# A gated cross-attention block in fp32 on one core: four stretches of one TensorE tiling in a pair's period, and a ring of four feed-forward chunks

### Which function is being tuned?

```python
# x, ctx: (8, 256, 128); 16 heads of 64; 128 memory keys and values beside the 256 of the context
q = (layernorm(x) @ wq + wq_b) ; k = concat(ctx @ wk + wk_b, mk) ; v = concat(ctx @ wv + wv_b, mv)
attn = softmax(q @ k.T / sqrt(64))                  # per batch and head, 256 x 384
x = x + tanh(g_xattn) * ((attn @ v) @ wo + wo_b)

t = layernorm(x)                                     # 8 experts of 176 features, the best 2 of a token
scores = softmax(t @ gate_w.T) ; combine = top-2 of scores, normalised, times 2.5
g = silu(t @ w_gate[e]) * (t @ w_up[e])
y = sum_e combine[:, e] * (g @ w_down[e])
x = x + tanh(g_ffn) * (y + (silu(t @ sw_gate) * (t @ sw_up)) @ sw_down)   # shared part: 352 features
```

### What does the change do?

In a pair's period the order on TensorE changes from S0 S1 M0 A0 (P) M1 S2 M2 M3 A1 A2 V N Q (O) K to S0 S1 M0 M1 A0 A1 A2 (P) M2 M3 S2 V N Q (O) K, where S, K and Q belong to one pair or the next, and A to the pair before. The second maximum piece goes to the first double bank instead of the second. The lists of the other engines follow. In the feed-forward part the ring gets a fourth buffer, in the room of the second half of the values, and the down product, the copy of the output and the result come one chunk later.

```diff
@@ -51,6 +51,7 @@
 OSLOT = 6
 RSLOT = 2
 RECIPS = 8
+RING = 4
 ROUTE_OPS = 15
 ROUTE_STEPS = 6
...
 PE_TURN = {"c": [(8, -4.14)], "w": [(8 * NBLK, -4.035), (8 * NBLK, -4.03)], "b": [(8 * NBLK, -2.02)], "x": [(8, -2.14)],
-           "Q": [(1, -1.28)], "K": [(1, -1.08)], "V": [(1, -1.34)],
-           "M": [(1, -0.82), (1, -0.65), (1, -0.54), (1, -0.52)], "N": [(1, -0.3)],
-           "S": [(1, 0.0), (1, 0.09), (1, 0.37)], "A": [(1, 1.2), (1, 1.52), (1, 1.6)],
-           "P": [(2, 2.29)], "O": [(4, 8.86)], "Z": [(8, 14.86)], "L": [(8, 17.86)], "G": [(8, 18.86)]}
+           "Q": [(1, -1.26)], "K": [(1, -1.08)], "V": [(1, -1.32)],
+           "M": [(1, -0.82), (1, -0.8), (1, -0.45), (1, -0.43)], "N": [(1, -0.27)],
+           "S": [(1, 0.0), (1, 0.09), (1, 0.59)], "A": [(1, 1.22), (1, 1.3), (1, 1.38)],
+           "P": [(2, 2.47)], "O": [(4, 8.86)], "Z": [(8, 14.86)], "L": [(8, 17.86)], "G": [(8, 18.86)]}
-            "Q": [(1, -1.2)], "K": [(1, -1.0)], "N": [(1, -0.25)], "E": [(1, 0.09), (1, 0.19), (1, 0.46)], "T": [(1, 1.69)],
-            "H": [(4, 6.35), (4, 6.42), (4, 7.32), (4, 7.4)], "Y": [(8, 8.93)], "L": [(8, 17.93)], "X": [(8, 19.1)]}
+            "Q": [(1, -1.18)], "K": [(1, -1.0)], "N": [(1, -0.22)], "E": [(1, 0.09), (1, 0.19), (1, 0.68)], "T": [(1, 1.48)],
+            "H": [(4, 6.6), (4, 6.95), (4, 7.6), (4, 7.95)], "Y": [(8, 8.93)], "L": [(8, 17.93)], "X": [(8, 19.1)]}
...
-            "u": [(8 * NBLK, -3.9)], "x": [(8, -1.98)], "Q": [(1, -1.14)], "K": [(1, -0.93)], "V": [(1, -1.27)],
-            "M": [(1, -0.8), (1, -0.62), (1, -0.52), (1, -0.42)],
-            "R": [(4, 4.7), (4, 4.8), (4, 4.95), (4, 5.0), (4, 5.13), (4, 5.31), (4, 5.7), (4, 5.82)], "Y": [(8, 12.98)],
-            "X": [(8, 14.98)], "N": [(8, 15.3)], "G": [(8, 15.8)],
-            "L": [(8, 18.04)], "H": [(8, 18.97), (8, 19.3), (8, 19.69), (8, 19.8), (8, 19.96), (8, 20.31)]}
+            "u": [(8 * NBLK, -3.9)], "x": [(8, -1.98)], "Q": [(1, -1.14)], "K": [(1, -0.93)], "V": [(1, -1.24)],
+            "M": [(1, -0.8), (1, -0.7), (1, -0.44), (1, -0.34)],
+            "R": [(4, 4.93), (4, 4.98), (4, 5.03), (4, 5.15), (4, 5.4), (4, 5.45), (4, 5.5), (4, 5.93)], "Y": [(8, 12.98)],
+            "X": [(8, 14.98)], "N": [(8, 15.45)], "G": [(8, 15.97)],
+            "L": [(8, 18.04)], "H": [(8, 18.97), (8, 19.42), (8, 19.5), (8, 19.95), (8, 20.42), (8, 20.5)]}
...
-             "W": [(1, -1.45)], "D": [(1, 0.38), (1, 0.66)], "C": [(4, 6.22), (4, 6.3), (4, 7.05), (4, 7.15)],
-             "B": [(4, 6.92), (4, 7.0), (4, 7.95), (4, 8.05)], "R": [(8, 16.1)], "U": [(8, 16.2), (8, 16.2), (8, 16.2), (8, 16.2)]}
+             "W": [(1, -1.45)], "D": [(1, 0.57), (1, 0.8)], "C": [(4, 6.36), (4, 6.46), (4, 7.3), (4, 7.43)],
+             "B": [(4, 7.06), (4, 7.19), (4, 8.06), (4, 8.19)], "R": [(8, 16.1)], "U": [(8, 16.2), (8, 16.2), (8, 16.2), (8, 16.2)]}
...
-FPE_TURN = {"G": 0.0, "U": 0.3, "P": -0.8, "R": 0.9, "D": 3.6, "Z": 17.5}
-FACT_TURN = {"L": 0.35, "A": 1.5, "Y": 17.0}
-FDVE_TURN = {"F": -6.0, "C": 0.2, "H": 0.68, "N": 4.0, "X": 17.9}
+FPE_TURN = {"G": 0.0, "U": 0.3, "P": -0.8, "R": 0.9, "D": 4.6, "Z": 18.5}
+FACT_TURN = {"L": 0.35, "A": 1.5, "Y": 18.0}
+FDVE_TURN = {"F": -6.0, "C": 0.2, "H": 0.68, "N": 4.0, "X": 18.9}
...
-            ("V", 0): -0.6, ("Q", 1): -0.32}
+            ("V", 0): -0.6}
...
-        hid = ffn_work[:, 2 * BLK:5 * BLK].rearrange("p (s t) -> p s t", s=3)
+        hid = [ffn_work[:, k * BLK:(k + 1) * BLK] for k in (2, 3, 4)] + [v_sb[:, 1, :, :].rearrange("p c n -> p (c n)")[:, 0:BLK]]
         yT = ffn_work[:, 5 * BLK:6 * BLK]
         res = ffn_work[:, 6 * BLK:7 * BLK]
-        hid_parts = (qk[:, :, :].rearrange("p a b -> p (a b)")[:, 0:6 * BLK]
-                     .rearrange("p (s r t) -> p s r t", s=3, r=2))
+        hid_parts = (qk[:, :, :].rearrange("p a b -> p (a b)")[:, 0:2 * RING * BLK]
+                     .rearrange("p (s r t) -> p s r t", s=RING, r=2))
...
-        S_DOUBLE, M_DOUBLE = (0, 1, 0), (2, 1, 2, 1)
+        S_DOUBLE, M_DOUBLE = (0, 1, 0), (2, 0, 2, 1)
...
@@ -669,7 +669,7 @@
                     if n % NJ == 0:
                         after(pe, ffn["y_sb"], n // NJ - 1)
                     for k, (wpart, hs) in enumerate(((0, 0), (1, 0), (0, 1))):
-                        ins = nc.tensor.matmul(bank_d[:, :], wd_parts[wpart][:, chunk(n), :], hid_parts[:, n % 3, hs, :],
+                        ins = nc.tensor.matmul(bank_d[:, :], wd_parts[wpart][:, chunk(n), :], hid_parts[:, n % RING, hs, :],
                                                start=(n % NJ == 0 and k == 0), stop=(n % NJ == NJ - 1 and k == 2))
...
-                    after(act, ffn["down"], n - 3)
-                    nc.scalar.activation(hid_parts[:, n % 3, 0, :], hid[:, n % 3, :], ACT.Copy).then_inc(ffn["hid_hi"], 1)
+                    after(act, ffn["down"], n - RING)
+                    nc.scalar.activation(hid_parts[:, n % RING, 0, :], hid[n % RING], ACT.Copy).then_inc(ffn["hid_hi"], 1)
...
                 def hid_up(n):
                     after(dve, ffn["silued"], n)
                     after(dve, ffn["upped"], n)
-                    after(dve, ffn["hid_lo"], n - 3)
-                    nc.vector.tensor_tensor(hid[:, n % 3, :], bank_u[n % 2], sil[:, n % 2, :], ALU.mult).then_inc(ffn["hid_up"], 1)
+                    after(dve, ffn["hid_lo"], n - RING)
+                    if n == RING - 1:
+
+                        after(dve, att["weighed"], PAIRS - 1)
+                    nc.vector.tensor_tensor(hid[n % RING], bank_u[n % 2], sil[:, n % 2, :], ALU.mult).then_inc(ffn["hid_up"], 1)
...
-                    nc.vector.tensor_tensor(hid[:, n % 3, :], bank_c[:, :], hid[:, n % 3, :], ALU.mult).then_inc(ffn["hid_all"], 1)
...
-                    after(dve, ffn["down"], n - 3)
-                    nc.vector.tensor_tensor(hid_parts[:, n % 3, 1, :], hid[:, n % 3, :], hid_parts[:, n % 3, 0, :].bitcast(F32),
+                    after(dve, ffn["down"], n - RING)
+                    nc.vector.tensor_tensor(hid_parts[:, n % RING, 1, :], hid[n % RING], hid_parts[:, n % RING, 0, :].bitcast(F32),
                                             ALU.subtract).then_inc(ffn["hid_lo"], 1)
...
-                    after(pool, ffn["down"], n - 3)
-                    nc.gpsimd.tensor_tensor(hid_parts[:, n % 3, 1, :], hid[:, n % 3, :], hid_parts[:, n % 3, 0, :].bitcast(F32),
+                    after(pool, ffn["down"], n - RING)
+                    nc.gpsimd.tensor_tensor(hid_parts[:, n % RING, 1, :], hid[n % RING], hid_parts[:, n % RING, 0, :].bitcast(F32),
                                             ALU.subtract).then_inc(ffn["hid_lo"], 1)
```

More of the change, by code:

```diff
@@ L1117, in hid_routed @@
                     after(dve, ffn["hid_up"], n)
-                    nc.vector.tensor_tensor(hid[:, n % 3, :], bank_c[:, :], hid[:, n % 3, :], ALU.mult).then_inc(ffn["hid_all"], 1)
+                    nc.vector.tensor_tensor(hid[n % RING], bank_c[:, :], hid[n % RING], ALU.mult).then_inc(ffn["hid_all"], 1)
                 def fetch(n):
```

### What does the profiler show before the change?

The page is one execution under the profiler, slowest core; times in us unless marked ns, Lnnn a source line. Parts: engine busy times, 40 slices in busy tenths (PEclk is TensorE's granted clock), DMA queues, the critical chain, the costliest instruction groups (busy, mean ns, idle before and its releaser), DMA issues.

```text
span 524.7 us, 9235 instructions
## 1 busy us (share of the span) xinstructions
PE 492.8 (94%) x3443; PEld 345.7 (66%) x3447; DVE 351.2 (67%) x620; ACT 289.3 (55%) x419; POOL 342.1 (65%) x275
## 2 busy tenths in 40 slices
PE   1889999999999999998999999899699899999996
PEld 0666666666667666665766676576467678787784
DVE  3766577656568766657876665776556886759663
ACT  3365555565654564655456465544765654575553
POOL 4435555993697599386759948644448685946563
PEclk9899999999999999999999999999899999999999
DMA  8600002300600410140032018103603300000000
GB/s 288 158 1 1 2 0 33 50 1 1 81 1 2 54 27 1 19 64 1 1 50 32 1 14 164 43 1 47 109 1 42 41 0 22 0 22 0 6 16 21
DMA packets 19516, 18.65 MB, mean 36 GB/s; under 512 B 3224, under 2 KB 14608, under 8 KB 19472
## 3 DMA queue, kind: packets, MB, share of 16 engines
q1 hardware_dynamic: 18272, 15.95, 17.6%
q10 hardware_dynamic: 1200, 2.12, 1.1%
HBM read 8.62 MB, written 1.05 MB: 18 GB/s over the span
## 4 chain that ended last, share of the span: by engine, by line
PE 84%; DVE 7%; issue 2%; ACT 2%; DMA 2%; POOL 1%; SPq 1%; POOLq 0%; DVEq 0%; ACTq 0%
PE double L651 13%; PE bank_o L579 11%; PE double L488 9%; PE double L556 7%; PE double L516 6%; PE bank_o L672 6%; PE double L501 5%; PE bank_o L572 5%; PE double L542 5%; PE double L546 4%; PE bank_o L613 3%; PE bank_s L600 3%; PE double L527 1%; DVE nmax L989 1%; DMA x_tok<-in_x 1%
## 5 line engine op out<-in xcount | busy, mean ns | idle before, releaser
L989 DVE TENSOR_REDUCE nmax<-double 128x2 fp32r<-128x768 f32 x128 | 119.6, 956 | 46.5 <-PE double L516 46.4
L810 ACT ACTIVATE probs<-double 128x1024 f32<-128x1024 f32 x96 | 95.8, 1023 | 54.1 <-PE double L556 38.8
L1248 POOL TENSOR_TENSOR psum_keys<-probs 128x1024 f32<-128x1024 f32 x30 | 71.4, 2380 | 59.5 <-ACT probs L810 37.3
L1297 POOL TENSOR_TENSOR qk<-ffn_work,qk 128x512 fp32r<-128x512 f32 x55 | 71.0, 1293 | 39.3 <-ACT qk L877 36.7
L1252 POOL TENSOR_TENSOR psum_keys<-psum_keys,probs 128x1024 f32<-128x1024 f32 x30 | 71.6, 2386 | 0.5 <-ACT probs L810 0.5
L1258 POOL TENSOR_TENSOR o_raw<-o_raw,r_bc 128x512 f32<-128x512 f32 x32 | 40.7, 1278 | 44.4 <-DMA r_bc<-recip 44.4
L579 PE MATMUL bank_o<-probs,v_sb 128*64 128x256 f32 x512 | 62.3, 385 | 0.0
L1112 DVE TENSOR_TENSOR ffn_work<-double,ffn_work 128x512 f32<-128x512 f32 x56 | 38.4, 687 | 32.2 <-PE double L651 25.6
L556 PEld LDWEIGHTS double<-qk 64*128 64x128 f32 x768 | 54.9, 185 | 4.1
L869 ACT ACTIVATE ffn_work<-double 128x512 f32<-128x512 f32 x56 | 33.4, 596 | 41.7 <-PE double L651 41.4
L556 PE MATMUL double<-qk 64*128 64x256 f32 x768 | 56.2, 278 | 0.0
(11 more groups left out here) (173 smaller groups left out, 857.0 us busy)
## 6 DMA issues: line engine op xcount, KB each, us to landing
r_bc<-recip SPq DMA_DIRECT2D x64, 128.0 KB, 3.7
x_tok<-in_x SPq DMA_DIRECT2D x4, 256.0 KB, 6.2
ffn_work<-in_ctx SPq DMA_DIRECT2D x4, 256.0 KB, 9.1
out<-ffn_work SPq DMA_DIRECT2D x3, 256.0 KB, 2.3
ffn_work<-in_L_ffn_w_gate SPq DMA_DIRECT2D x1, 704.0 KB, 5.9
ffn_work<-in_L_ffn_w_up SPq DMA_DIRECT2D x1, 704.0 KB, 6.4
bv_room<-in_L_ffn_w_down SPq DMA_DIRECT2D x8, 88.0 KB, 3.0
probs<-in_L_xattn_wq_w ACTq DMA_DIRECT2D x1, 512.0 KB, 3.9
```

The lines of the kernel that those rows point to most:

```text
L810: nc.scalar.activation(probs[:, gp % PSLOT, j, :, :], double_of("S", n)[:, :, :], ACT.Exp).then_inc(att["exped"], 1)
L989: nc.vector.tensor_reduce(nmax[:, gp % 2, c:c + DK + 1:DK], double_of("M", n)[:, :, 0:T], axis=AX.X, op=ALU.max, negate=True).then_inc(att ...
L1248: nc.gpsimd.tensor_tensor(total, at[:, 0], at[:, 1], ALU.add).then_inc(att["summed1"], 1)
L1297: nc.gpsimd.tensor_tensor(hid_parts[:, n % 3, 1, :], hid[:, n % 3, :], hid_parts[:, n % 3, 0, :].bitcast(F32), ALU.subtract).then_inc(ffn[ ...
```

### How long did it take before?

| what | value |
|---|---|
| time, median of 3 runs (lowest, highest) | 526.94 us (525.98, 530.07) |
| profiled execution: its time, and its span | 526.91 us, 524.7 us |
| TensorE busy, share of the span | 492.8 us (94%) |
| VectorE, ScalarE, GpSimd busy | 351.2, 289.3, 342.1 us |
| chain that ended last | TensorE 84%, VectorE 7%, issue 2%, ScalarE 2% |
| from 100 to 200 us (attention): TensorE busy | 99.82 us |
| from 440 to 510 us (feed-forward): TensorE busy | 70.00 us |
| granted TensorE clock, mean | 0.99 |

### What was expected?

The prediction took TensorE to bound the kernel, so only its order within attention pairs could pay: 0.2 to 0.3 us over 32 pairs, about 8 us, plus perhaps 0.6 us at the tail, gave 518.5 us, between 511.5 and 525.5.

### What happened to the run time?

The kernel now needs 1.6% less time.

The changed kernel took 517.98 us (median of 4 runs, 517.74 to 519.77) against 526.46 us (4 runs), a ratio of 0.9844 with a 95% interval of 0.9811 to 0.9877: about 8.2 us less. The profiled executions show 8.8 us, a span of 515.9 instead of 524.7 us.

The account below looks back on a forecast made before the run.

Parts of the forecast that it names:

- one change of TensorE's tiling less: Attention pair, weighing: joined into one piece it takes 1.02 plus 1.88 us less about 0.15 us, an estimate.
- a wait between the maxima that falls away: Attention pair: the last two maxima take 0.43 instead of 0.64 us, where the fourth had waited for the second's reduction.
- a pair gains 0.2 to 0.3 us: Attention on TensorE: values start at 172.4 instead of 172.67 us in the replayed pair; about 8 us over 32 pairs.
- VectorE's reductions of them ending just in time: Attention pair: the two last reductions, 1.82 us from 171.4, end just at the maxima's transposition, about 173.2; no slack.
- The late score piece: Attention pair: the score piece placed after the last two maxima takes 0.95 us and brings the values to 172.4 us.
- The strongest way to be slower: Attention: VectorE late with the last maxima, 0.55 us more wait per pair, 17.6 us, about 536 us; chance of slower 0.07.
- The longer ring: Feed-forward part: removes almost no wait; one more down product behind the last chunk covers perhaps 0.6 us at the tail.

### Why the predicted time held, and its reason did not

The forecast was 518.5 us and the kernel took 518.0 us. But the sum behind it was wrong: it took a gain of 0.2 to 0.3 us in each of 32 pairs, about 8 us, from one change of TensorE's tiling less and from a wait between the maxima that falls away. The real gain, 8.2 us by the ratio and 8.8 us between the traces, came in the main from a few stalls of the old schedule, and the two sizes agree by chance.

**The main cause** is the places of side work on VectorE and ScalarE. The old lists put a block's routing step (small operations on the experts' scores) ahead of the low part of the keys, or ahead of a maximum that TensorE waits for, and the rounding of the gate weights ahead of the copy that frees the output bank. TensorE waited 0.93, 0.99, 1.86 and 3.29 us in pairs 19, 20, 28 and 30, and around the end of the last of these waits the granted clock was 0.66 over 5 us. The change of the lists that came along with the new order took these apart: the four pairs give 5.7 of the 8.8 us. With only these two kinds of side work moved and TensorE's order and the ring left as they were, the kernel took 519.0 us, a ratio of 0.985 to the kernel before, as the whole change (0.984); the routing steps alone gave 0.989, the weights alone 0.9945. With the new order and the routing steps at their old times the kernel took 528.0 us, as slow as the one before.

**The step that failed: a pair gains 0.2 to 0.3 us.** The forecast let TensorE run at its own pace behind the last two maxima, with VectorE's reductions of them ending just in time. From pair 1 to pair 18 the traces show 196.30 us before and 196.50 us after. In a pair without denominators the time from the first score piece to the transposition of the maxima was 7.82 us before and 7.79 us after, and its terms can be followed:
- The weighing in one piece saves what was forecast: it took 0.91 + 1.83 = 2.74 us where its two parts had taken 1.02 + 1.88 = 2.90, which is 0.16 us against an estimate of 0.15, for which the forecast had shown no row.
- The wait of the fourth maximum for the second's reduction went, but the second now waits 0.25 us for the first exponential. The four maxima with their waits take 1.18 us where they took 1.17. The forecast saw this wait, and gave the first two maxima 0.62 us; they took 0.72.
- The late score piece took 1.04 us up to the values, not the 0.95 us read before, and the values 0.87 instead of 0.81 us up to the transposition. Both ends are now set by VectorE: the values start about 0.05 us after the reduction of the third maximum, whose bank they use, and the transposition about 0.05 us after that of the fourth, in every pair from 3 to 30; before, the values had 1.2 us to spare and the transposition mostly 1.0 us. The forecast did not see that the values wait for that bank. The score piece also has a change of tiling at its new end; what that alone costs no run here separates from the wait.

So of a forecast gain of 0.27 us per pair 0.03 was left: what the weighing saved, TensorE waits for VectorE.

The Trainium skill, "TensorEngine Tiling (Array Packing)", Key Properties, says that a change of tiling mode drains TensorE. The traces agree, and give its size here: the first weighing piece took 1.02 us when another tiling followed (1.01 us in pairs where no exponential was waited for) and 0.91 us when the next piece did.

**The rival that came, but small.** The strongest way to be slower was VectorE late with the last maxima, by 0.55 us in each pair, which would have given 536 us. It was late, by at most the 0.15 us of the third point above in such a pair, enough to eat the gain and not enough to lose time. Once it cost more: in pair 30, where no values stand between, TensorE's transposition waited 0.80 us for the last reduction.

**The step that held.** The longer ring was put at perhaps 0.6 us; taken out of the changed kernel it left the part behind pair 31 0.4 us longer in the trace. The medians differ by 1.5 us, 519.5 against 518.0, with intervals that overlap.

**What the forecast did not look at.** It read one regular pair and multiplied by 32. The list of TensorE's waits by line, or the lengths of all pairs, would have shown pairs of 14.8 and 15.5 us beside kin of 13.4 to 13.6, and the diff moves the very steps that stood there.

Open stays what lowered the clock in the slower executions with the new order and the old routing, which took up to 530.9 us, since only one of 525.6 us is traced. Of the 2.1 us behind pair 31, 1.3 us also came with only the two kinds of side work moved: there TensorE waited 1.19 instead of 2.29 us for the split routing weights, and the granted clock was 1.00 from 405 to 425 us, where the kernel before had 0.87 from 415 to 420 and 0.79 from 420 to 425 us. Another 0.4 us is the ring. How the 1.3 us divides between wait and clock, and where the rest comes from, is not shown.

### What carries over to other kernels?

Before a reordering is priced as a gain per period times the periods, lay the periods' lengths side by side: when most are alike and a few are longer by 1 to 3 us, the stalls in those few are the first thing that a new schedule can win, and they can be had by moving the side tasks alone. When work of several tilings is reordered, price the piece with the neighbours that it will have, ask which reader still holds the bank that it moves to, and replay the engine that TensorE then follows, here VectorE with its reductions, as closely as TensorE itself. And credit a change's parts by undoing them one at a time: here the old kernel with its side tasks retimed was as fast as the whole change, so the new order that names the change added nothing measurable to them.

### What did the runs show of the hardware?

A VectorE operation on 8 elements per partition can last as long as a GpSimd operation beside it: the cast of a routing step took 0.16 us with GpSimd idle, 0.74 us in the kernel before and 1.85 us with the new order and the old routing; there it ended at 337.59 us, when GpSimd's sum of 2.39 us from 335.17 us ended, and the next TENSOR_SCALAR took 1.12 instead of 0.17 us. The Trainium skill, "SBUF — State Buffer", Who interferes with whom, says that casts and tensor-scalar operations of VectorE can take a pair of ports that it shares with GpSimd, and that whoever comes second is blocked for the whole instruction of the first; these rows agree. So a step whose four operations took 0.6 us with GpSimd idle kept TensorE waiting up to 2.85 us, and its place beside GpSimd's list counted as much as its place in VectorE's.

The granted clock did not follow the length of a wait alone. In the feed-forward part TensorE waited 2.3 us for the split routing weights in several of these kernels; with the new order and the old routing the clock was 0.68 in the 5 us around it, and in the changed kernel, behind a wait of 2.31 us at 409.60 us, it stayed at 1.00:

```profile
415.00:420.00 5.00, 2.90 (x10) 2.42 (x11) 5.00 (x21) 2.82 (x6) 3.79 (x3) 0.68 0.01 2
```

```profile
405.00:415.00 10.00, 6.20 (x30) 4.49 (x28) 9.93 (x28) 4.34 (x9) 8.03 (x7) 1.00 0.00 1
```
